# A graph network's two edge loops: more buffers, and count items of 4 destinations by 196 low parts

## The chip, the cores and the metric

One core of a Trainium2 chip runs the whole program. The metric is the device time of one execution in microseconds. The engines are TensorE (PE, with its weight loads as PEld), VectorE (DVE), ScalarE (ACT), GpSimd (POOL) and SyncE (SP). ACT, POOL and SP also issue transfers (DMAs).

## The reference

Four graph layers run on 6250 nodes of 64 features and 200000 edges that are sorted by destination. Each is of the form `x = x + layer(relu(layernorm(x)))`. What matters here:

```
# layer 0: attention over the edges of each destination
g = leaky_relu(xl[src] + xr[dst] + edge_attr_16 @ W_e, 0.2)
ex = exp(einsum(g, att) - segment_max(dst))
out = segment_sum(xl[src] * ex / denom[dst], dst)
# layer 1: four steps of neigh = segment_sum(emb[col], row)
# layer 2: messages of the edges
Y = relu(concat(H[src], edge_attr_64) @ M_W.T + M_b);  Z = segment_sum(Y, dst)
# layer 3: two hops of h = segment_sum(norm * h[row], col)
```

Layers 1 and 3 need no edge data, so they are computed with the dense count matrix A (how many edges go from each node to each node), of 6272 x 6272 bf16.

## The kernel before

The edges lie in 1568 chunks of 128. The stages run one after the other: constants and segment ends, the node table and one-hot counts of sources, `item_columns`, `edge_loop`, the combine of layer 0, layer 1 (which reads A), `sum_chunks` for layer 2 (which also transposes A), and layer 3 (which reads the transposed A).

**Items and A.** The destinations are cut into windows of `WIN` = 8. A window of A is a tile of 128 rows (8 destinations by `HI` = 16 high parts of the source) and `LO` = 392 columns (the low parts). An item is one chunk inside one window. With NW = 784 windows there are 1568 + 784 - 1 = 2351 items, in `CH` = 2 lanes of `CI` = 1176. `item_columns` makes the columns for them: `IT` = 19 tiles of 128 items. It compares 1568 keys for each tile (L1437), gathers the rows of the chunks (L1420 and L1422, two gathers for each tile), and then works on rows of 19 x 128 = 2432 elements.

**The edge loop** (`edge_loop`) has 28 turns of `SL` = 8 steps, and a step holds `GQ` = 7 chunks. In one step:

- POOL gathers 7 x 128 rows of the node table with 7 indirect DMAs (L562). It waits for the messages of eight steps ago, because `gl` has 56 chunks.
- DVE makes the 0/1 matrix `S` (L665) from `dall`, the destinations spread over all partitions. In seven of the eight steps it then makes for each lane `ohv` (L674) and `ohl` (L677), the one-hot forms of `CJ` = 6 items. It goes on with the logits of the step before (L685 to L692), a softmax in steps 1 and 5, messages in steps 2 and 6.
- PE does two matmuls for each item: L578 forms the count tile, and L581 adds what the item before it in the lane left in `acc`, scaled by whether both lie in the same window. Between items it does the expansions (L597) and sums (L619).
- ACT copies each item's tile from PSUM to one of `CR` = 6 buffers `acc` of its lane (L802). It first waits until the store of the item that had this buffer has landed (`s_st`). On the same queue it issues the loads of `dall` (L759), `ea` and `xe` (L751, L752).
- SP stores `acc` to A (L543), once for each item, in order, the two lanes in turn. It first reads the target row from `g.flush` with a register load (L541). The row lies out of bounds unless the item is the last of its window, and `bounds_check="skip_entire_dma"` drops the store then. So each turn has 84 items, of which about 28 (784 windows in 28 turns) are stored.

`dall` has two buffers, loaded one step ahead; `o`, from which the sums of 28 chunks are stored, has one.

**The sum loop** (`sum_chunks`) has 98 steps of two groups of 8 chunks. POOL gathers the 8 chunks of a group with 8 indirect DMAs (L1035), DVE makes `S` (L953) and adds the gathered rows to PE's product (L959), ACT applies the relu, PE sums, and ACT stores. All buffers are in pairs, one for each group of a step.

Of the kernel before, what the change touches and what calls it, by code (L numbers as in the profile page):

```python
# [7 lines left out]
I32 = mybir.dt.int32  # L8
# [20 lines left out]
WIN = 8  # L29
# [6 lines left out]
CI = 1176  # L36
CJ = 6
CB = 7
CR = 6
# [407 lines left out]
def edge_loop(nc, g):  # L447
# [7 lines left out]
    with Stage(nc, "att") as st:  # L455
# [41 lines left out]
        dall = [st.sb(f"dall{k}", [P, GQ, P], I32) for k in range(2)]  # L497
# [12 lines left out]
        o = st.sb("o", [P, GB, W0 + HEADS])  # L510
# [12 lines left out]
        s_ends, s_out = st.sem("ends"), st.sem("out")  # L523
        s_ix = [st.sem(f"ix{s}") for s in range(R)]
        s_dall = [st.sem(f"dall{k}") for k in range(2)]
# [8 lines left out]
        with st.block() as block:  # L534
# [35 lines left out]
            def _(pe):  # L570
                def item(i, t, c, m):
# [9 lines left out]
                    nc.tensor.matmul(pc[c][m % 2][:, 0:LO], ohv[c][h][:, m, :, 1], acc[c][(m - 1) % CR][:, :],  # L581
# [42 lines left out]
                def turn(i):  # L624
                    for t in range(SL):
# [5 lines left out]
                        for m in range(CJ):  # L631
# [5 lines left out]
                            expand(t, m)  # L637
                            if m == CJ - 1:
                                expand(t, GQ - 1)
# [16 lines left out]
            def _(dve):  # L656
                v = nc.vector

                def same(i, t):
                    s, k = divmod(t, NQ)  # L660
                    n = i * SL + t
                    if not known(n, SL):
                        dve.wait_ge(s_sum, n + (1 - SL))
                    dve.wait_ge(s_dall[k % 2], i * (16 * SL // 2) + (16 * (t // 2) + 16))
                    v.tensor_tensor(S[s][:, k * GQ:(k + 1) * GQ, :], dall[k % 2][:, :, :],  # L665
                                    spread(dst[:, bass.ds(i * (R * GB) + t * GQ, GQ)].unsqueeze(2), [P, GQ, P]),
                                    ALU.is_equal).then_inc(s_S, 1)
# [77 lines left out]
            def _(act):  # L745
# [9 lines left out]
                def load_dst(n, k):  # L755
                    c0 = n * GQ
                    if not known(n, 2):
                        act.wait_ge(s_S, n + (-1))
                    act.dma_start(dall[k % 2][:, :, :].rearrange("p g e -> p (g e)"),  # L759
                                  g.d["dst"][bass.ds(c0 * P, GQ * P)].partition_broadcast(P)).then_inc(s_dall[k % 2], 16)  # L760
# [17 lines left out]
                def by_edge(b):  # L778
# [4 lines left out]
                    wait_reuse(act, s_out, b * 16)  # L783
# [4 lines left out]
                    nc.scalar.activation(o[:, :, W0:W0 + HEADS], topb, ACT.Copy).then_inc(s_top, 1)  # L788

                def keep_sums(b, q):  # L790
                    act.wait_ge(s_sum, b * NQ + (q + 1))
                    nc.scalar.activation(o[:, q * GQ:(q + 1) * GQ, 0:W0],  # L792
                                         pm[:, 0:GQ * W0].rearrange("p (c w) -> p c w", w=W0), ACT.Copy).then_inc(s_ev, 1)
                    if q == NQ - 1:
                        act.wait_ge(s_ev, b * NQ + NQ)
                        act.wait_ge(s_top, b + 1)
                        act.dma_start(g.tot0[:, bass.ds(b * GB, GB), :], o[:, :, :]).then_inc(s_out, 16)

                def count(i, t, c, m):
                    wait_reuse(act, s_st[c][m], i * (16 * CB) + 16 * t)  # L800
                    act.wait_ge(s_mm[c], i * (CB * CJ) + (t * CJ + m + 1))
                    nc.scalar.activation(acc[c][m][:, :], pc[c][m % 2][:, 0:LO], ACT.Copy).then_inc(s_acc[c], 1)  # L802

                def turn(i):
                    if known(i, 1):
# [3 lines left out]
                        load_dst(0, 0)  # L809
                        for n in range(3):  # L810
                            load_group(n, n, 0, 0)
                    final = isinstance(i, int) and i == TURNS - 1
                    for t in range(SL):
# [3 lines left out]
                        if not (final and t == SL - 1):  # L817
                            load_dst(i * SL + (t + 1), k + 1)
                        if k == 2 and first:
                            weights(b - 1)  # L820
                        for m in range(CJ):
# [5 lines left out]
                            if k == 2 and first and m == 2:  # L827
                                by_edge(b - 1)
# [4 lines left out]
                            if k == 3 and first and m in (2, 5):  # L833
                                keep_sums(b - 1, m // 3)
                            if k < 2 and second and m == 3:
                                keep_sums(b - 2, 2 + k)

                turns(act, TURNS, turn)
                keep_sums(LAST - 1, 2)
                keep_sums(LAST - 1, 3)  # L840
                weights(LAST)
                by_edge(LAST)
                for q in range(NQ):
                    keep_sums(LAST, q)
                act.wait_ge(s_out, 16 * NBT)
# [19 lines left out]
def sum_chunks(nc, g, name, wb):  # L865


    with Stage(nc, name) as st:
        R = 2
# [8 lines left out]
        ixs = [st.sb(f"ixs{s}", [P, G], I32) for s in range(R)]  # L878
        dall = [st.sb(f"dall{s}", [P, G, P], I32) for s in range(R)]
        ea = [st.sb(f"ea{s}", [D, G * P]) for s in range(R)]  # L880
        S = [st.sb(f"S{s}", [P, G, P]) for s in range(R)]
        gl = [st.sb(f"gl{s}", [P, G, D]) for s in range(R)]
        t1 = [st.sb(f"t1{s}", [P, G, D]) for s in range(R)]
        msg = [st.sb(f"msg{s}", [P, G, D]) for s in range(R)]
        o = [st.sb(f"o{s}", [P, G, D]) for s in range(R)]
# [6 lines left out]
        s_da, s_S, s_msg, s_mm, s_ev, s_out, s_a, s_st = (  # L892
            [st.sem(f"{k}{s}") for s in range(R)] for k in ("da", "S", "msg", "mm", "ev", "out", "a", "st"))
        s_ea, s_ix, s_mb, s_t1 = ([st.sem(f"{k}{s}") for s in range(R)] for k in ("ea", "ix", "mb", "t1"))
        s_gl = [st.gather_sem(g, f"gl{s}") for s in range(R)]
# [29 lines left out]
        with st.block() as block:  # L925

            @block.sync
            def _(sp):
                def body(u, dt, b, n, h):
# [4 lines left out]
                    for s in range(R):  # L934
                        c0 = u * (R * G) + s * G
                        wait_reuse(sp, s_gl[s], u * (16 * G))
                        sp.dma_start(ixs[s][:, :], g.d["src_cols"][:, bass.ds(c0, G)]).then_inc(s_ix[s], 16)
                        wait_reuse(sp, s_S[s], u)
                        sp.dma_start(dall[s][:, :, :].rearrange("p g e -> p (g e)"),
                                     g.d["dst"][bass.ds(c0 * P, G * P)].partition_broadcast(P)).then_inc(s_da[s], 16)  # L940
                        wait_reuse(sp, s_mb[s], u)
                        sp.dma_start(ea[s][:, :], g.d["ea64T"][:, bass.ds(c0 * P, G * P)]).then_inc(s_ea[s], 16)
# [4 lines left out]
            def _(dve):  # L947
                def body(u, dt, b, n, h):
                    for s in range(R):
                        c0 = u * (R * G) + s * G  # L950
                        wait_reuse(dve, s_mm[s], u)
                        dve.wait_ge(s_da[s], u * 16 + 16)
                        nc.vector.tensor_tensor(  # L953
                            S[s][:, :, :], dall[s][:, :, :],
                            spread(dst[:, bass.ds(c0, G)].unsqueeze(2), [P, G, P]), ALU.is_equal)\
                            .then_inc(s_S[s], 1)
                        dve.wait_ge(s_mb[s], u + 1)
                        dve.wait_ge(s_gl[s], u * (16 * G) + 16 * G)
                        nc.vector.tensor_tensor(t1[s][:, :, :], pb[s][:, :, :], gl[s][:, :, :], ALU.add)\  # L959
# [5 lines left out]
            def _(pe):  # L965
                def body(u, dt, b, n, h):
                    for s in range(R):
                        wait_reuse(pe, s_t1[s], u)
                        pe.wait_ge(s_ea[s], u * 16 + 16)
                        for j in range(G):  # L970
                            mm = nc.tensor.matmul(pb[s][:, j, :], ea[s][:, j * P:(j + 1) * P], wbs[:, :],  # L971
# [12 lines left out]
                    for s in range(R):  # L984
                        wait_reuse(pe, s_ev[s], u)
                        pe.wait_ge(s_S[s], u + 1)
                        pe.wait_ge(s_msg[s], u + 1)
                        for j in range(G):
                            mm = nc.tensor.matmul(pm[s][:, j, :], S[s][:, j, :], msg[s][:, j, :], start=True, stop=True)  # L989
# [5 lines left out]
            def _(act):  # L995
                def body(u, dt, b, n, h):
# [12 lines left out]
                    for s in range(R):  # L1009
                        wait_reuse(act, s_mm[s], u)  # L1010
                        act.wait_ge(s_t1[s], u + 1)
                        nc.scalar.activation(msg[s][:, :, :], t1[s][:, :, :], ACT.Relu).then_inc(s_msg[s], 1)  # L1012
                    for s in range(R):
                        c0 = u * (R * G) + s * G
                        wait_reuse(act, s_out[s], u * 16)
                        act.wait_ge(s_mm[s], u + 1)
                        nc.scalar.activation(o[s][:, :, :], pm[s][:, :, :], ACT.Copy).then_inc(s_ev[s], 1)
                        act.wait_ge(s_ev[s], u + 1)
                        act.dma_start(tot_rows(g, c0), o[s][:, :, :]).then_inc(s_out[s], 16)

                steps(act, body)
                for s in range(R):
                    act.wait_ge(s_out[s], 16 * (NG // R))
# [1032 lines left out]
```

## Time and profile before

| | us |
|---|---|
| median of 3 runs | 7029.53 (7010.7 to 7030.91) |
| the profiled execution | 7044.12 (span of the core 7042.3) |
| edge loop, first gather to last | 711.9 to 3155 |
| layer 1 and what lies around it | 3157 to 4241 |
| sum loop, first gather to last | 4241.9 to 6319 |
| item columns | 558.2 to 701.6 |

In a stage where one engine is never idle without a reason of its own, that engine sets the pace; the idle time before its instructions tells which it is. The queue rows of SP (`SPq`) are instructions that issue transfers and are not counted as busy.

### The profile page before, as it was taken

The numbers are of one execution on the slowest core, as the hardware profiler recorded it, in microseconds if no ns is written. First come the engines' busy times: TensorE is split into PE (matmuls) and PEld (weight loads), VectorE is DVE, ScalarE is ACT, GpSimd is POOL, SyncE is SP. The second block draws the span as 40 slices with busy tenths as digits, with TensorE's granted clock in tenths as the row PEclk, the third lists the DMA queues.
The fourth block names the chain that finished last, engine by engine and source line by source line (L and its number), as shares of the span: only waits on it lengthen the run. The fifth ranks groups of instructions, "written<-read, shape, count | busy, mean of one in ns | idle before, by whom it ended". The sixth has DMA issues, their size and how long they took to land. (4 is left out here: it accounts for less than half of the span.)

```text
span 7042.3 us, 115532 instructions
## 1 busy us (share of the span) xinstructions
PE 4960.3 (70%) x35142; PEld 4213.8 (60%) x35142; DVE 3134.5 (45%) x3916; ACT 1792.4 (25%) x3844; POOL 3964.7 (56%) x3496
## 2 busy tenths in 40 slices
PE   0041788888888888881299976777877777770698
PEld 0040455555555555551299976777777777770698
DVE  2585777777777777771722121111111111112422
ACT  0000455555555555540000002222222222220000
POOL 0273788888888888875000006777777777765000
PEclk9955888888888888885599985555555555555898
DMA  7011555555555555551299956666666666651795
GB/s 315 19 33 47 138 148 153 147 147 150 147 147 146 149 146 150 147 139 36 76 368 364 366 182 194 194 204 197 201 196 196 206 197 205 199 175 28 285 387 233
DMA packets 661030, 1260.27 MB, mean 179 GB/s; under 512 B 173453, under 2 KB 467662, under 8 KB 635160
## 3 DMA queue, kind: packets, MB, share of 16 engines
q1 hardware_dynamic: 382552, 725.95, 30.1%
q10 hardware_dynamic: 166656, 412.78, 17.3%
q0 software_dynamic: 111424, 117.64, 9.0%
q14 instruction: 319, 2.61, 0.1%
q8 instruction: 79, 1.29, 0.1%
HBM read 926.24 MB, written 487.07 MB: 201 GB/s over the span
## 5 line engine op out<-in xcount | busy, mean ns | idle before, releaser
L562 POOL DMA_INDIRECT att_gl<-tab_l,att_ix x1568 | 1966.1, 1254 | 487.4 <-issue 462.8
L1035 POOL DMA_INDIRECT sum_gl<-tab_l,sum_ixs x1568 | 1562.5, 996 | 563.4 <-issue 497.4
L802 ACT ACTIVATE att_acc<-att_pc 128x392 bf16<-128x392 f32 x2352 | 1085.5, 496 | 1420.6 <-PE att_pc L581 1269.7
L578 PE MATMUL att_pc<-att_ohl,att_ohv 128*128 128x392 bf16 x2352 | 857.7, 365 | 290.2 <-DVE att_ohl L677 289.8
L989 PE MATMUL sum_pm<-sum_msg,sum_S 128*128 128x64 f32 x3136 | 678.4, 409 | 456.3 <-ACT sum_msg L1012 456.2
L581 PE MATMUL att_pc<-att_acc,att_ohv 128*128 128x392 bf16 x2352 | 848.7, 361 | 163.9 <-ACT att_acc L802 157.0
L989 PEld LDWEIGHTS sum_pm<-sum_msg,sum_S 128*128 128x128 f32 x3136 | 651.5, 317 | 489.8 <-issue 489.8
L959 DVE TENSOR_TENSOR sum_t<-sum_pb,sum_gl 128x512 f32<-128x512 f32 x196 | 135.6, 692 | 1668.8 <-DMA sum_gl<-tab_l,sum_ixs 1441.2
L971 PE MATMUL sum_pb<-sum_wbs,sum_ea 64*128 64x64 f32 x3136 | 694.5, 419 | 25.5 <-DMA sum_ea<-in_ea64T 25.5
L971 PEld LDWEIGHTS sum_pb<-sum_wbs,sum_ea 64*128 64x128 f32 x3136 | 676.1, 329 | 37.1 <-DMA sum_ea<-in_ea64T 25.7
L597 PEld LDWEIGHTS att_pl<-att_xe,att_S 128*128 128x128 f32 x3136 | 578.7, 207 | 158.0 <-issue 135.1
L1646 PE MATMUL l_pn<-l_E,l_a 128*128 128x192 bf16 x7203 | 603.3, 246 | 12.0 <-DVE l_E L1517 12.0
L1646 PEld LDWEIGHTS l_pn<-l_E,l_a 128*128 128x128 bf16 x7203 | 595.7, 98 | 14.0 <-issue 12.2
L578 PEld LDWEIGHTS att_pc<-att_ohl,att_ohv 128*128 128x128 bf16 x2352 | 306.2, 130 | 414.9 <-DVE att_ohl L677 304.2
L581 PEld LDWEIGHTS att_pc<-att_acc,att_ohv 128*128 128x128 bf16 x2352 | 243.7, 104 | 497.2 <-ACT att_acc L802 432.2
L677 DVE TENSOR_TENSOR att_ohl<-att_c_lo,cnt_lo 128x2352 bf16<-128x2352 f16 x392 | 539.3, 1376 | 0.0
L619 PE MATMUL att_pm<-att_msg,att_S 128*128 128x69 f32 x3136 | 519.3, 316 | 14.5 <-ACT att_o L792 10.7
L597 PE MATMUL att_pl<-att_xe,att_S 128*128 128x64 f32 x3136 | 527.9, 265 | 0.0
L219 POOL MEMSET tab_hT<- 1x6272 f32 x2 | 10.6, 5318 | 891.2 <-POOLq L209 891.2
L1002 ACT ACTIVATE sum_at<-sum_pt 128x512 bf16<-128x512 f32 (+1 forms) x637 | 306.8, 594 | 739.8 <-PE sum_pt L981 739.8
L619 PEld LDWEIGHTS att_pm<-att_msg,att_S 128*128 128x128 f32 x3136 | 477.0, 230 | 21.3 <-issue 17.2
L1881 PE MATMUL l_pn<-l_E,l_at 128*128 128x192 bf16 x4802 | 404.4, 248 | 57.8 <-DVE l_E L1517 57.8
(310 smaller groups left out, 5360.1 us busy)
## 6 DMA issues: line engine op xcount, KB each, us to landing
A<-att_acc SPq DMA_DIRECT2D x2352, 98.0 KB
l_a<-A SPq DMA_DIRECT2D x147, 1568.0 KB, 8.9
l_at<-AT SPq DMA_DIRECT2D x98, 1568.0 KB, 8.5
att_dall<-in_dst ACTq DMA_DIRECT2D x224, 448.0 KB
sum_dall<-in_dst SPq DMA_DIRECT2D x196, 512.0 KB, 5.0
sum_a<-A SPq DMA_DIRECT2D x49, 1568.0 KB, 9.9
AT<-sum_at ACTq DMA_DIRECT2D x49, 1568.0 KB, 7.1
tot<-att_o ACTq DMA_DIRECT2D x56, 1022.0 KB
```

The source lines that it names most:

```text
L562: nc.gpsimd.indirect_dma_start(out=gl[s][:, c, :], out_offset=None, in_=g.tab_l, in_offset=bass.IndirectOffsetOnAxis(ap=ix[s][:, c:c + 1], ...
L578: nc.tensor.matmul(pc[c][m % 2][:, 0:LO], ohv[c][h][:, m, :, 0], ohl[c][h][:, m // 2, :, m % 2], start=True, stop=False)
L581: nc.tensor.matmul(pc[c][m % 2][:, 0:LO], ohv[c][h][:, m, :, 1], acc[c][(m - 1) % CR][:, :], start=False, stop=True).then_inc(s_mm[c], 1)
L597: mm = nc.tensor.matmul(pl[k % 2][:, j * D:(j + 1) * D], S[t // NQ][:, k * GQ + j, :], xe[k][:, j, :], start=False, stop=j == GQ - 1, skip ...
L619: mm = nc.tensor.matmul(pm[:, j * W0:(j + 1) * W0], S[s][:, q * GQ + j, :], msg[:, q * GQ + j, :], start=True, stop=True)
L677: v.tensor_tensor(ohl[c][h][:, :, :, :], spread(c_lo2[:, :, :].unsqueeze(1), [P, CJ // 2, LO, 2]), spread(g.lo[:, bass.ds(n0, CJ)].rearran ...
L802: nc.scalar.activation(acc[c][m][:, :], pc[c][m % 2][:, 0:LO], ACT.Copy).then_inc(s_acc[c], 1)
L971: mm = nc.tensor.matmul(pb[s][:, j, :], ea[s][:, j * P:(j + 1) * P], wbs[:, :], start=True, stop=True)
L989: mm = nc.tensor.matmul(pm[s][:, j, :], S[s][:, j, :], msg[s][:, j, :], start=True, stop=True)
L1035: nc.gpsimd.indirect_dma_start(out=gl[s][:, j, :], out_offset=None, in_=g.tab_l, in_offset=bass.IndirectOffsetOnAxis(ap=ixs[s][:, j:j + 1] ...
L1646: mm = nc.tensor.matmul(pn[k][q // 2][:, q % 2 * 3 * D:(q % 2 + 1) * 3 * D], a[c][:, t, q * P:(q + 1) * P], E3[p % 2][:, c * PIECE + t, :] ...
L1881: mm = nc.tensor.matmul(pn[s][:, 0:3 * D], at[s][:, q * P:(q + 1) * P], E3[hop][:, q, :], start=(q == 0), stop=(q == NT - 1))
```

## The change

- `WIN` = 4: `HI` = 32, `LO` = 196, NW = 1568. There are 3135 items, in two lanes of `CI` = 1568, `CJ` = 8 for each lane and step, so 112 items in a turn (before: 84). `IT` = 25. A has the same bytes in the same places; each window is stored as 128 rows of 392 bytes (before: 784 bytes).
- `acc` has `CR` = 8 buffers a lane.
- In the edge loop `dall` has 4 buffers, loaded three steps ahead, and `o` has 2.
- In the sum loop the buffers in SBUF are in fours (`RB` = 4), and the waits for their reuse look two steps back instead of one. The PSUM tiles stay in pairs.

```
-WIN = 8
+WIN = 4
-CI = 1176
-CJ = 6
+CI = 1568
+CJ = 8
-CR = 6
+CR = 8
...
-        dall = [st.sb(f"dall{k}", [P, GQ, P], I32) for k in range(2)]
+        dall = [st.sb(f"dall{k}", [P, GQ, P], I32) for k in range(NQ)]
-        o = st.sb("o", [P, GB, W0 + HEADS])
+        o = [st.sb(f"o{s}", [P, GB, W0 + HEADS]) for s in range(R)]
...
                 def load_dst(n, k):
-                    if not known(n, 2):
-                        act.wait_ge(s_S, n + (-1))
+                    if not known(n, NQ):
+                        act.wait_ge(s_S, n + (1 - NQ))
...
                 def count(i, t, c, m):
-                    wait_reuse(act, s_st[c][m], i * (16 * CB) + 16 * t)
+                    n, times = t * CJ + m, CB * CJ // CR
+                    wait_reuse(act, s_st[c][n % CR], i * (16 * times) + 16 * (n // CR))
...
-                        if not (final and t == SL - 1):
-                            load_dst(i * SL + (t + 1), k + 1)
+                        if not (final and t + 3 >= SL):
+                            load_dst(i * SL + (t + 3), (k + 3) % NQ)
...
-        R = 2
+        R, RB = 2, 4
...
                     for s in range(R):
-                        wait_reuse(pool, s_t1[s], u)
-                        pool.wait_ge(s_ix[s], u * 16 + 16)
+                        q = h * R + s
+                        wait_earlier(pool, s_t1[s], u)
+                        pool.wait_ge(s_ix[q], dt * 16 + 16)
```

SP's instructions, at the start of the edge loop, before (`cnt_flush` holds the target rows, `ISA` is the wait for ACT's copy):

```order
L541 TENSOR_LOAD cnt_flush
L543 ISA [waits att_acc0]
L543 DMA A<-att_acc_0 128x392
L541 TENSOR_LOAD cnt_flush
L543 ISA [waits att_acc1]
L543 DMA A<-att_acc_0 128x392
```

The same after:

```order
L542 TENSOR_LOAD cnt_flush
L544 ISA [waits att_acc0]
L544 DMA A<-att_acc_0 128x196
L542 TENSOR_LOAD cnt_flush
L544 ISA [waits att_acc1]
L544 DMA A<-att_acc_0 128x196
```

The three instructions of an item are the same with half the columns; a step has 16 such triples instead of 12.

ACT's instructions around the end of step 1 of the first turn, before (`att_mm` is PE's count of items, `att_st` the landing of a store):

```order
L802 ACTIVATE att_acc_5<-att_pc_1 128x392 [waits att_mm0,att_st0_5]
L802 ACTIVATE att_acc_5<-att_pc_1 128x392 [waits att_mm1,att_st1_5]
L759 DMA att_dall<-in_dst 128x896 [waits att_S]
L802 ACTIVATE att_acc_0<-att_pc_0 128x392 [waits att_mm0,att_st0_0]
L802 ACTIVATE att_acc_0<-att_pc_0 128x392 [waits att_mm1,att_st1_0]
```

After:

```order
L803 ACTIVATE att_acc_6<-att_pc_0 128x196 [waits att_mm0,att_st0_6]
L803 ACTIVATE att_acc_6<-att_pc_0 128x196 [waits att_mm1,att_st1_6]
L803 ACTIVATE att_acc_7<-att_pc_1 128x196 [waits att_mm0,att_st0_7]
L803 ACTIVATE att_acc_7<-att_pc_1 128x196 [waits att_mm1,att_st1_7]
L759 DMA att_dall<-in_dst 128x896 [waits att_S]
```

The load of `dall` stands at the same place, behind 16 copies instead of 12, and is for a step two later; each copy still waits for the landing of the store that last used its buffer, now 16 items back instead of 12.

DVE's instructions of the first step, before:

```order
L665 TENSOR_TENSOR att_S<-att_dall,att_dst 128x896
L674 TENSOR_TENSOR att_ohv_0<-att_c_row,cnt_vals 128x1536
L677 TENSOR_TENSOR att_ohl_0<-att_c_lo,cnt_lo 128x2352
L674 TENSOR_TENSOR att_ohv_0<-att_c_row,cnt_vals 128x1536
L677 TENSOR_TENSOR att_ohl_0<-att_c_lo,cnt_lo 128x2352
```

After:

```order
L665 TENSOR_TENSOR att_S<-att_dall,att_dst 128x896
L674 TENSOR_TENSOR att_ohv_0<-att_c_row,cnt_vals 128x2048
L677 TENSOR_TENSOR att_ohl_0<-att_c_lo,cnt_lo 128x1568
L674 TENSOR_TENSOR att_ohv_0<-att_c_row,cnt_vals 128x2048
L677 TENSOR_TENSOR att_ohl_0<-att_c_lo,cnt_lo 128x1568
```

Nothing moves; the first of each pair grows by a third and the second shrinks by a third.

## Rows read from the trace of the kernel before

**Rows 1.** Busy time by stretch: edge loop, sum loop, item columns; first its columns.
```profile
core 0: us, PE busy (x) PEld busy (x) DVE busy (x) ACT busy (x) POOL busy (x), PEclk, DMA share, GB/s
711.00:3157.00 2446.00, 2015.00 (x11502) 1374.51 (x11503) 1854.67 (x2396) 1240.70 (x2790) 1966.11 (x1568) 0.87 0.53 147
4241.00:6320.00 2079.00, 1626.38 (x8651) 1570.07 (x8652) 360.24 (x391) 531.66 (x1026) 1562.47 (x1568) 0.52 0.64 198
558.00:701.60 143.60, 8.18 (x38) 6.08 (x38) 74.39 (x73) 0.00 (x0) 37.46 (x40) 0.52 0.17 49
```

**Rows 2.** The page's groups of the two gather trains (busy, mean | idle before).
```profile
L562 POOL DMA_INDIRECT att_gl<-tab_l,att_ix x1568 | 1966.1, 1254 | 487.4 <-issue 462.8
L1035 POOL DMA_INDIRECT sum_gl<-tab_l,sum_ixs x1568 | 1562.5, 996 | 563.4 <-issue 497.4
```

**Rows 3.** Waits in the edge and sum loops: us in total, times, longest.
```profile
DVE att_S L665 <- DMA att_dall<-in_dst: 90.0, 63, 8.5
POOL att_gl L562 <- DMA att_ix<-in_src_cols: 13.1, 12, 9.7
...
POOL sum_gl L1035 <- DMA sum_ixs<-in_src_cols: 52.6, 14, 48.7
```

**Rows 4.** Timeline of one step, DVE and POOL: start us, us, engine, line.
```profile
1514.39 0.94 POOL L562 DMA_INDIRECT att_gl<-tab_l,att_ix  x1 [0.30 <-issue]
...
1515.38 1.09 DVE L665 TENSOR_TENSOR att_S<-att_dall,att_dst 128x896 f32<-128x896 int32 x1
...
1515.63 1.67 POOL L562 DMA_INDIRECT att_gl<-tab_l,att_ix  x1 [0.30 <-issue]
...
1516.39 0.95 DVE L674 TENSOR_TENSOR att_ohv<-att_c_row,cnt_vals 128x1536 bf16<-128x1536 f16 x1
...
1517.26 1.38 DVE L677 TENSOR_TENSOR att_ohl<-att_c_lo,cnt_lo 128x2352 bf16<-128x2352 f16 x1
...
1517.60 1.85 POOL L562 DMA_INDIRECT att_gl<-tab_l,att_ix  x1 [0.30 <-issue]
```

**Rows 5.** SP's queue in the edge loop: its stores, and its wait.
```profile
721.95 2426.99 SPq L543 DMA_DIRECT2D A<-att_acc  x2352
...
SPq L543 <- ACT att_acc L802: 465.8, 295, 13.1
```

**Rows 6.** SP's queue: four stores one by one, and five in a row.
```profile
1214.00 0.07 SPq L543 DMA_DIRECT2D A<-att_acc  x1
...
1214.65 0.34 SPq L543 DMA_DIRECT2D A<-att_acc  x1
...
1215.62 0.34 SPq L543 DMA_DIRECT2D A<-att_acc  x1
...
1216.53 0.08 SPq L543 DMA_DIRECT2D A<-att_acc  x1
...
2558.12 2.82 SPq L543 DMA_DIRECT2D A<-att_acc  x5
```

**Rows 7.** Groups by line: operations of the edge loop, and one of layer 1.
```profile
L802 ACT ACTIVATE att_acc<-att_pc 128x392 bf16<-128x392 f32 x2352 | 1085.5, 496 | 1420.6 <-PE att_pc L581 1269.7 <-issue 114.9 <-ACT att_o L792 18.1
...
L685 DVE TENSOR_TENSOR att_t<-att_pl,att_gl 128x448 f32<-128x448 f32 x224 | 139.1, 621 | 201.4 <-DMA att_gl<-tab_l,att_ix 119.3 <-PE att_pl L597 76.8 <-issue 4.4
...
L1646 PE MATMUL l_pn<-l_E,l_a 128*128 128x192 bf16 x7203 | 603.3, 246 | 12.0 <-DVE l_E L1517 12.0
...
L677 DVE TENSOR_TENSOR att_ohl<-att_c_lo,cnt_lo 128x2352 bf16<-128x2352 f16 x392 | 539.3, 1376 | 0.0
...
L674 DVE TENSOR_TENSOR att_ohv<-att_c_row,cnt_vals 128x1536 bf16<-128x1536 f16 x392 | 373.9, 954 | 0.0
```

**Rows 8.** Groups by line in the item columns.
```profile
L1437 DVE TENSOR_SCALAR_CACHE_REDUCE items_junk<-items_key,items_item 128x1568 f32<-128x1568 f32 x19 | 35.1, 1846 | 0.7
```

**Rows 9.** Transfers from 1100 to 2500 us: one queue, and one load (us to landing).
```profile
q1 hardware_dynamic: 64654, 45.09, 10.1%
...
att_xe<-xe ACTq DMA_DIRECT2D x129, 224.0 KB, 2.8
```

More of the change, by code:

```diff
@@ L522, in edge_loop @@
             "S", "pl", "t1", "L", "LT", "sub", "exp", "back", "xb", "exm", "msg", "sum", "ev", "top"))
-        s_ends, s_out = st.sem("ends"), st.sem("out")
+        s_ends = st.sem("ends")
+        s_out = [st.sem(f"out{s}") for s in range(R)]
         s_ix = [st.sem(f"ix{s}") for s in range(R)]
-        s_dall = [st.sem(f"dall{k}") for k in range(2)]
+        s_dall = [st.sem(f"dall{k}") for k in range(NQ)]
         s_ea, s_xe = ([st.sem(f"{k}{q}") for q in range(NQ)] for k in ("ea", "xe"))
@@ L833, in turn @@
                             if k == 3 and first and m in (2, 5):
-                                keep_sums(b - 1, m // 3)
+                                keep_sums(b - 1, 1 - s, m // 3)
                             if k < 2 and second and m == 3:
-                                keep_sums(b - 2, 2 + k)
+                                keep_sums(b - 2, s, 2 + k)
                 turns(act, TURNS, turn)
-                keep_sums(LAST - 1, 2)
-                keep_sums(LAST - 1, 3)
+                keep_sums(LAST - 1, 0, 2)
+                keep_sums(LAST - 1, 0, 3)
                 weights(LAST)
-                by_edge(LAST)
+                by_edge(LAST, 1, TURNS - 1)
                 for q in range(NQ):
-                    keep_sums(LAST, q)
-                act.wait_ge(s_out, 16 * NBT)
+                    keep_sums(LAST, 1, q)
+                for s in range(R):
+                    act.wait_ge(s_out[s], 16 * TURNS)
         old = st.sb("old", [P, LO], BF16)
@@ L877, in sum_chunks @@
         eye = st.sb("eye", [P, P], BF16)
[L878 to L885, printed above, removed]
+        ixs = [st.sb(f"ixs{s}", [P, G], I32) for s in range(RB)]
+        dall = [st.sb(f"dall{s}", [P, G, P], I32) for s in range(RB)]
+        ea = [st.sb(f"ea{s}", [D, G * P]) for s in range(RB)]
+        S = [st.sb(f"S{s}", [P, G, P]) for s in range(RB)]
+        gl = [st.sb(f"gl{s}", [P, G, D]) for s in range(RB)]
+        t1 = [st.sb(f"t1{s}", [P, G, D]) for s in range(RB)]
+        msg = [st.sb(f"msg{s}", [P, G, D]) for s in range(RB)]
+        o = [st.sb(f"o{s}", [P, G, D]) for s in range(RB)]
         a = [st.sb(f"a{s}", [P, NP], BF16) for s in range(R)]
@@ L891, in sum_chunks, with wait_earlier @@
         s_c, s_k, s_one, s_go, s_tp, s_tv = (st.sem(k) for k in ("c", "k", "one", "go", "tp", "tv"))
[L892 to L895, printed above, removed]
+        s_msg, s_mm, s_ev, s_a, s_st, s_mb, s_t1 = (
+            [st.sem(f"{k}{s}") for s in range(R)] for k in ("msg", "mm", "ev", "a", "st", "mb", "t1"))
+        s_da, s_S, s_out, s_ea, s_ix = ([st.sem(f"{k}{s}") for s in range(RB)] for k in ("da", "S", "out", "ea", "ix"))
+        s_gl = [st.gather_sem(g, f"gl{s}") for s in range(RB)]
+        def wait_earlier(eng, sem, u):
+            if not (isinstance(u, int) and u < 2):
+                eng.wait_ge(sem, u - 1)
         Arows = g.A[0:NP * HI, :].rearrange("(n h) l -> n (h l)", h=HI)
@@ L1400, in item_columns @@
         end = st.sb("end", [1, 2])
+        NB = len(range(0, IT, 4))
         pt = [st.ps(f"pt{k}", [P, 4, P]) for k in range(2)]
```

106 lines of the change are left out of this document (55 added, 51 removed).

## The prediction

> **What bounds the kernel now.** I read the busy time by stretch first. The edge loop takes 2446 us and the sum loop 2079 us of the 7042 us span; no engine is over 83% busy in either [rows 1]. So the next view is what stands in front of the gathers of the two loops. In the edge loop POOL is busy 1966 us and idle 487 us, and 463 us of the idle time is "issue", 0.30 us in front of each of 1568 gathers: together the whole stage [rows 2]. Only the first gather really waits (9.7 us, its indices) [rows 3]. The sum loop reads the same way: 1563 us busy and 497 us of issue, and of the 66 us that are left 48.7 us are the wait before the first gather [rows 2, 3]. POOL's gather train sets the pace of both loops, and never for want of a buffer.
>
> A gather takes 0.94 us, and the next starts 1.24 us after it; 1568 of them would take 1950 us. In the edge loop their mean is 1.25 us instead of 0.94, that is 486 us more [rows 2]. The timeline shows where: the gather that starts at 1515.63, inside DVE's L665, takes 1.67 us and ends 0.94 us after L674 has begun; the one at 1517.60, inside L677 (1.38 us), takes 1.85 us [rows 4]. A gather that begins while DVE runs one of these two-input operations waits for its end.
>
> Then I looked at the engine that no busy column shows, SP's queue. Its 2352 stores stretch over 2427 us, and it waited for ACT's copies 466 us of that [rows 5]. So SP works 1961 us, 0.83 us an item: 70 of the 87 us of a turn. Single stores show two kinds [rows 6]: after a short one (0.07 us, the row lies out of bounds and nothing is sent) the next follows 0.65 us later (five in a row need 0.69 us each); after a real one (0.34 us) it takes 0.97 and 0.91 us, of which I take 0.94. The rest of each cycle is the register load, the arithmetic and the wait instruction, which no buffer shortens.
>
> **The change part by part.**
>
> *SP's stores.* Items go from 2352 to 3136. The windows go from 784 to 1568 and each is stored once, so all 784 new items are real stores: 1568 short and 1568 real. SP's work becomes 1961 + 784 x 0.94 = 2698 us, or 96.4 us a turn. POOL needs 87 us a turn at most. **SP's queue becomes the bound of the edge loop.** From below: if the 1961 us hold some waiting that the view does not count, every cycle is as short as in the bursts, 1568 x (0.67 + 0.94) = 2524 us. From above: every short cycle 0.75 us and every real one 1.01 us, which is what 1961 us over 1568 short and 784 real ones gives if the gap between the kinds is 0.26 us: 2760 us. I take 2700, near the measured mean. Does SP ever idle then? An item can be made when the store 16 items back has landed. The nearest row for a landing is 2.8 us for another transfer [rows 9], some 3.5 items; so about 11 items, 9 us, may lie ready when no new ones are made, in the step without items and before the next one-hots are there. That gap is about four logits operations of 0.62 us [rows 7], 2.5, + `S` 1.1 [rows 4] + one pair of one-hots 2.2 (below) + the first matmuls and copy, some 0.9 = 6.7 us. SP bridges it, and I count nothing here. The store train is now 2427 us long, so it grows by 273 us.
>
> *The end of the loop.* Today the last gather (3155) comes 6 us after the last store, and the last step's work follows it. After, the gathers are long done and the last step, without items, runs while SP empties its backlog. I take 12 us off (between 0 and 15).
>
> *Item columns.* The compares go from 19 to 25, 6 x 1.89 us = 11.3 us (1.85 us each [rows 8] and its read-out). Twelve more gathers cost 12 x 1.25 = 15.0 us. DVE's other work there is 74.4 - 35.1 - 1.6 = 37.7 us [rows 1, 8], nearly all on rows that grow from 2432 to 3200 elements: + 32%, 12 us. All of it is one chain with nothing beside it: + 38 us, to which a little goes for longer transfers: + 39.
>
> *Work in the edge loop that SP's pace now covers.* DVE's one-hots: 0.52 ns an element between L674 and L677 [rows 7], so `ohv` goes from 0.95 to 1.22 us and `ohl` from 1.38 to 0.97, a pair from 2.33 to 2.19 us. One gather passes for each pair, so the gather train would shorten by 2 x 0.14 us in each of 196 steps, 55 us, less a few cases where the phase turns against it: 42 us. Nothing of it shows while SP sets the pace. PE has 32 matmuls of 196 columns a step instead of 24 of 392: L1646, of 192 columns, comes every 603.3/7203 = 0.084 us [rows 7], so 2.7 us instead of 4. ACT has 16 copies instead of 12 of half the size; between 0.34 and 0.50 us each (0.50 is today's [rows 7]), 5.5 to 8 us a step, under SP's 13.8.
>
> *More buffers.* `dall` ahead by three steps removes DVE's 90 us of waits [rows 3]; the second `o`, at most a few. DVE is not the bound, neither before nor after: 0. In the sum loop the four buffers could give back only the 17 us that POOL waited after its first gather [rows 2, 3], and these are parts of the 0.3 us issue gaps: 0. `S` could meet the gathers in another phase; today's 1568 x (0.996 - 0.944) = 82 us of such waiting may become 60 to 110. I take 0.
>
> *What a page says against the change.* Stores fall from 784 to 392 bytes a row. Today 64654 packets of this queue take 10.1% of the 16 transfer engines [rows 9], 0.035 us a packet; twice as many of the same price make it 20%, on top of the 53% of the stage [rows 1]. The Trainium skill (DMA: Bandwidth & Descriptors, Specifications) says that transfers below 512 bytes do a read-modify-write. If that doubled the price of a packet, the share would be 40% and the stage at 83%, still not the bound; the sum stays as it is.
>
> **The sum.** + 273 - 12 + 39 = + 300 us. The profiled execution took 7044.1 us, so 7344 us in its terms; it lies 15 us above the median of 7029.5, to which I apply the same difference: **7330 us**, 4.3% slower.
>
> **The rivals.**
>
> *POOL keeps the pace.* SP's cycles would have to shrink to 85 us for 112 items, 0.76 us on average, for instance if much of the 1961 us were hidden waiting, or if a real store of half-size rows cost no more than a short one. Against it: short and real cycles are seen back to back at 0.65 and 0.94, mean 0.80 even in bursts, which is 89 us. For it: nothing in the busy table points to SP. Then the edge loop gains the 42 us and the item columns cost 39: 7029.5 - 3 = 7027 us, no change. The Trainium skill (GPSIMD Engine Reference, its table) says that GpSimd shares its SBUF interfaces with DVE instructions that have two SBUF inputs. The trace agrees [rows 4], and by that rule alone this would be the outcome. Below the range by far, so it decides the sign: the point is 0.76 us an item.
>
> *SP's pace with holes.* ACT's copies wait for landings, and behind them on ACT's queue stand the loads, `by_edge` and the sums' copies, for which PE waits before it makes the next items. PE's granted clock matters too: its mean is 0.87 now, and 0.52 in the sum loop where PE is idler [rows 1]; fewer columns a step make it idler here, and more stretches at the lower of its two levels, 1.2 GHz, lengthen the way to the next item. If a gap in production outlasts the 9 us of backlog by 4 us once a turn, that adds 28 x 4 = 112 us: 7440 us.
>
> *The buffers do what they say and pay.* They remove waits of DVE and SP only, where nothing ends late. Even if all 17 us in the sum loop and 3 us in the edge loop came back with POOL at the pace, it would be 7007 us, 0.3% faster than now. I give it the few cases in which the first rival holds and DVE's phases also turn out well.
>
> **How the numbers follow.** Forecast (SP's queue binds, no holes) 0.72; SP with holes 0.15; POOL keeps the pace 0.08; with a gain by the buffers besides 0.05. The range reaches from SP's bursts, 2524 us of stores (+ 97 - 12 + 39 = + 124, 7154), halfway up because a mean is rarely all bursts: 7210, to the rival with holes, 7440. The rivals with POOL at the pace are left out. A measurement of this kernel tells about 0.3% (21 us) from no change: faster by more 0.05, within it 0.07, slower 0.88.
>
> **What would show it.** The SP queue should show 3136 stores over about 2700 us, with under 50 us waited for ACT, where it was 466. POOL's gathers should now wait for messages (L714), some 250 us. ACT's copies should wait for no engine that is late, but for landings. The item columns should take 182 us instead of 143. The sum loop should stay at 2079 us within 30 us. It would be wrong if SP still waits for ACT by hundreds of us (then holes, or POOL), or if a real store's cycle is not 0.94 us.

## The result, and the profile after

The changed kernel takes **7334.8 us** (median, 7320.5 to 7340.4) beside 7030.2 us of the kernel before: a ratio of 1.0431, 95% interval 1.0413 to 1.0448, 304.6 us slower. The forecast was 7330 us. The profiled execution of after has a span of 7331.8 us beside 7042.3 of before, 289.5 us more, and all terms below are of these two spans.

First the busy time of the same three stretches, in the columns of [rows 1] (lines of after are numbered up to 15 higher):

```profile
747.00:3476.00 2729.00, 2240.89 (x13016) 1746.01 (x13016) 1799.17 (x2392) 1120.29 (x3566) 1892.36 (x1568) 0.70 0.54 132
4532.00:6610.00 2078.00, 1645.44 (x8738) 1582.75 (x8736) 362.91 (x400) 529.01 (x1026) 1562.35 (x1568) 0.52 0.66 200
558.00:738.00 180.00, 9.17 (x50) 6.63 (x50) 95.74 (x89) 0.00 (x0) 47.46 (x52) 0.53 0.15 50
```

The edge loop is 283 us longer while DVE, ACT and POOL each have less to do in it than before. PE is busy 226 us longer, at a mean clock of 0.70 instead of 0.87, and its share of the stage stays at 82%. The busy columns don't say what got worse. SP's queue does; first its stores (start, length of the whole train), then its wait, to be held against [rows 5]:

```profile
757.36 2728.63 SPq L544 DMA_DIRECT2D A<-att_acc  x3136
```
```profile
SPq L544 <- ACT att_acc L803: 18.8, 9, 10.6
```

Before, SP waited 466 us of 2427 for the copies; now it waits 19 us of 2729, 14 of them in the first 50 us of the loop. It works nearly all the time, 2710 us, and the other engines end up waiting for it. These are the gather trains of after, as in [rows 2], and then the waits behind them:

```profile
L563 POOL DMA_INDIRECT att_gl<-tab_l,att_ix x1568 | 1892.4, 1207 | 844.6 <-issue 468.5
L1049 POOL DMA_INDIRECT sum_gl<-tab_l,sum_ixs x1568 | 1562.3, 996 | 522.2 <-issue 477.7
```
```profile
POOL att_gl L563 <- DVE att_msg L714: 364.0, 51, 12.6
```
```profile
ACT att_acc L803 <- DMA A<-att_acc: 441.6, 382, 3.6
```
```profile
DVE att_msg L714 <- ACT att_xb L785: 338.8, 55, 8.9
...
DVE att_S L665 <- DMA att_dall<-in_dst: 7.8, 1, 7.8
```

The rows make a chain from the queue back to the gathers. ACT's copies wait 442 us for landed stores. Behind the copies on ACT's queue stands `by_edge`, so DVE's messages wait 339 us for `xb`. POOL may not overwrite gathered rows before the messages are made, and waits 364 us. DVE's wait for `dall`, 90.0 us in [rows 3], is 7.8 us: the buffers did that, and it shows nowhere in the loop's length.

### The profile page after: what moved, and what is told of

It reads as the page before. It is cut to its first block and busy times, and to the rows that moved or that the text cites. A ratio compares the mean times of both kernels' runs of the same rounds, so it can differ in the third digit from the quotient of the medians.

```text
span 7331.8 us, 124756 instructions
## 1 busy us (share of the span) xinstructions
PE 5198.6 (71%) x36722; PEld 4588.8 (63%) x36722; DVE 3099.5 (42%) x3932; ACT 1672.2 (23%) x4628; POOL 3900.7 (53%) x3508
## 5 line engine op out<-in xcount | busy, mean ns | idle before, releaser
L1049 POOL DMA_INDIRECT sum_gl<-tab_l,sum_ixs x1568 | 1562.3, 996 | 522.2 <-issue 477.7
L803 ACT ACTIVATE att_acc<-att_pc 128x196 bf16<-128x196 f32 x3136 | 966.1, 333 | 1836.9 <-PE att_pc L582 1155.3
L582 PE MATMUL att_pc<-att_acc,att_ohv 128*128 128x196 bf16 x3136 | 928.5, 311 | 406.9 <-ACT att_acc L803 390.6
L579 PE MATMUL att_pc<-att_ohl,att_ohv 128*128 128x196 bf16 x3136 | 932.7, 312 | 114.1 <-DVE att_ohl L677 113.9
L582 PEld LDWEIGHTS att_pc<-att_acc,att_ohv 128*128 128x128 bf16 x3136 | 364.3, 116 | 707.5 <-ACT att_acc L803 628.1
L598 PEld LDWEIGHTS att_pl<-att_xe,att_S 128*128 128x128 f32 x3136 | 693.1, 266 | 154.9 <-issue 146.8
L598 PE MATMUL att_pl<-att_xe,att_S 128*128 128x64 f32 x3136 | 723.6, 327 | 0.0
L620 PE MATMUL att_pm<-att_msg,att_S 128*128 128x69 f32 x3136 | 596.5, 348 | 9.9 <-ACT att_o L792 8.6
L579 PEld LDWEIGHTS att_pc<-att_ohl,att_ohv 128*128 128x128 bf16 x3136 | 485.0, 155 | 150.5 <-DVE att_ohl L677 125.2
L620 PEld LDWEIGHTS att_pm<-att_msg,att_S 128*128 128x128 f32 x3136 | 554.4, 263 | 14.1 <-issue 9.5
L674 DVE TENSOR_TENSOR att_ohv<-att_c_row,cnt_vals 128x2048 bf16<-128x2048 f16 x392 | 477.9, 1219 | 0.0
```

The costliest lines, as they stand in the source:

```text
L579: nc.tensor.matmul(pc[c][m % 2][:, 0:LO], ohv[c][h][:, m, :, 0], ohl[c][h][:, m // 2, :, m % 2], start=True, stop=False)
L598: mm = nc.tensor.matmul(pl[k % 2][:, j * D:(j + 1) * D], S[t // NQ][:, k * GQ + j, :], xe[k][:, j, :], start=False, stop=j == GQ - 1, skip ...
L620: mm = nc.tensor.matmul(pm[:, j * W0:(j + 1) * W0], S[s][:, q * GQ + j, :], msg[:, q * GQ + j, :], start=True, stop=True)
L674: v.tensor_tensor(ohv[c][h][:, :, :, :], spread(c_row2[:, :, :].unsqueeze(1), [P, CJ, P, 2]), spread(g.vals[:, bass.ds(n0, CJ), :].unsquee ...
L803: nc.scalar.activation(acc[c][n % CR][:, :], pc[c][m % 2][:, 0:LO], ACT.Copy).then_inc(s_acc[c], 1)
L1049: nc.gpsimd.indirect_dma_start(out=gl[q][:, j, :], out_offset=None, in_=g.tab_l, in_offset=bass.IndirectOffsetOnAxis(ap=ixs[q][:, j:j + 1] ...
```

## The experiments

Each kernel was timed beside the kernel before on the same chip; a ratio has its 95% interval behind it. "Train" is the time from the first to the last store or gather of a loop in the profiled execution.

**Each half of the change alone.** First the buffers, with the old item sizes:

```diff
-WIN, CI, CJ, CR = 4, 1568, 8, 8
+WIN, CI, CJ, CR = 8, 1176, 6, 6
```

> The changed kernel with the old items (8 destinations, 392 low parts, 2352 items), so only the buffers of both loops are changed. Theory of the forecast, mended by the profile of the changed kernel: the buffers do nothing in the edge loop (2427 us of stores, 2446 us of gathers, within 10 us), and the 37 us that the sum loop became shorter come from its buffers alone, because GpSimd's 13 pauses of up to 4.7 us in that loop go. That gives 7030 - 37 = about 6993 us. Rival: the pauses or their absence hang on something else in the changed kernel, the sum loop stays at 2076 us and the time at 7030. A third: the buffers move DVE's phases in the edge loop, by up to 30 us either way.

Measured: 7022.1 us, ratio 0.9981 (0.9969 to 0.9992), 13 to 15 us less. That is less than half of the 37 us expected. Sum loop: the gather train is 2041.0 us instead of 2076.3, as expected. Edge loop: 2459.5 instead of 2442.9, since the gathers meet DVE's operations in another phase (503 us above 0.944 us each, instead of 486). The third possibility took half of the gain back.

Then the items alone, on the kernel before:

> The kernel before with the new items alone (4 destinations, 196 low parts, 3136 items), no buffers added. Theory: SyncE's queue of stores sets the pace of the edge loop with the new items, 2729 us of stores as in the changed kernel, since DVE's waits for dall lay beside it: 7335 + 37 (what the buffers gave in the sum loop) = about 7372 us; item columns 182 us, store train 2700 to 2740 us. Rival: two buffers for dall, with more to wait for, make holes of their own: 7390 or more. A second rival: the buffers caused a part of the slowdown, then it lies under 7350.

Measured: 7378.0 us, ratio 1.0483 (1.0462 to 1.0505). Store train and wait:

```profile
757.82 2740.63 SPq L543 DMA_DIRECT2D A<-att_acc  x3136
```
```profile
SPq L543 <- ACT att_acc L801: 22.0, 10, 10.9
```

The item sizes make the whole loss, and SP's queue is full here too. (The eight buffers `acc` of a lane come with the items in this kernel; no run has them apart.) The other buffers are no part of the loss: they hide some 40 us of it, nearly all in another loop. In this one DVE waits 214 us for `dall` without them, and the store train is only 12 us longer.

**Taking SP's work away from the changed kernel.** Nothing is left out; four rows come with one load:

```diff
-    row = sp.value_load(g.flush[0:1, bass.ds(i * (CB * CJ) + (c * CI + m), 1)])
+    if m % 4 == 0:
+        rows = [<one load of 4 values> for c in range(CH)]
+    row = rows[c][m % 4]
```

> The changed kernel, with the rows of four items of a lane read into registers by one load instead of by four; stores, waits and everything else are the same. Theory: SyncE's instructions set the pace. A load and the arithmetic ahead of it take 0.27 + 0.09 us; three of four go, 3136 x 0.75 x 0.36 = 847 us less if a load of four costs what a load of one costs. SyncE's work falls from 2710 to about 1860 us, under the 2385 us that the gathers need, so these set the pace again: 7335 - 2729 + 2385 = about 6990 us, and SyncE waits for ScalarE's copies some 450 us or more. If a load of four values costs as much as four, only the arithmetic goes, 190 us: 7145 us. Rival (the stores themselves, their landings at 392 bytes a row, or the production of items set the pace): 7335 us, nothing changes.

Measured: 6989.7 us, ratio 0.9936 (0.9914 to 0.9957). Same stores, same bytes, 345 us less than the changed kernel:

```profile
758.46 2384.13 SPq L548 DMA_DIRECT2D A<-att_acc  x3136
```
```profile
SPq L548 <- ACT att_acc L807: 555.1, 457, 10.4
```
```profile
ACT att_acc L807 <- DMA A<-att_acc: 2.2, 2, 1.1
```
```profile
L567 POOL DMA_INDIRECT att_gl<-tab_l,att_ix x1568 | 1918.8, 1224 | 488.1 <-issue 461.0
```

SP works 2384 - 555 = 1829 us instead of 2710, 0.37 us less for each of the 2352 loads that are gone, and POOL's gathers run through again. This speaks against every account in which landings, rows of 392 bytes or the making of items set the pace: stores, rows and items are the same here. (TensorE's mean granted clock is 0.78 in this loop, beside 0.70 in the changed kernel with the same matmuls; it did not set the pace there, since SP hardly waited for items.) ACT's 442 us for landings were a consequence of the full queue and fell to 2.

**Adding SP's work to the kernel before**, in two doses:

```diff
     row = sp.value_load(g.flush[0:1, bass.ds(i * (CB * CJ) + (c * CI + m), 1)])
+    again = sp.value_load(<the same>)          # one dose: if c == 0 and m % 2 == 0
+    row = again + again - row
```

> The kernel before, in which SyncE reads the row of every second item of lane 0 (588 of the 2352) once more and makes the row from both, which gives the same row. Theory: a load with its arithmetic costs 0.36 to 0.42 us and the two additions 0.14, some 0.52 us; 588 x 0.52 = 306 us, so SyncE's work grows from 1961 to about 2270 us and stays under the 2427 us that the gathers set: no change, 7030 to 7045 us, and the wait for ScalarE's copies falls from 466 to about 160 us. Rival: the slack isn't usable (each delay of a store delays the items and the loads behind them): +100 us or more.

> The same with every item: 2352 x 0.52 = 1223 us more, SyncE's work about 3180 us, 750 us above the pace of the gathers: 7030 + 750 = about 7780 us, waits for ScalarE's copies near 0. Rival: instructions of SyncE's queue run beside its transfers and the time grows by less than 300 us.

Measured: 7029.8 us, ratio 0.9991 (0.9977 to 1.0005), for every fourth item; 7445.3 us, ratio 1.0587 (1.0553 to 1.0621), for each. The trains and waits of the two:

```profile
719.17 2415.12 SPq L546 DMA_DIRECT2D A<-att_acc  x2352
```
```profile
SPq L546 <- ACT att_acc L805: 239.4, 157, 12.1
```
```profile
728.01 2829.34 SPq L545 DMA_DIRECT2D A<-att_acc  x2352
```
```profile
SPq L545 <- ACT att_acc L804: 16.4, 7, 11.2
```

With the small dose SP works 2176 us, 215 more than before, and the time stands still: the wait for the copies pays. With the full dose it works 2813 us, 852 more, and the train grows by 402. Each load with its additions costs 215/588 = 0.366 and 852/2352 = 0.362 us; both doses and the kernel with fewer loads (0.375) agree. I had set 0.52, of which 0.14 for the two additions, so instead of 750 us there are 407, and the time lies 335 us under the 7780 expected; which part was set too high these runs don't tell. The form of the answer (nothing, until SP's work passes the 2430 to 2440 us of the gathers, and all of it afterwards) is what the theory said.

**What holds the gathers.** On the kernel of buffers alone, `ohl` is written in two instructions:

```diff
-v.tensor_tensor(ohl[c][h][:, :, :, :], ...).then_inc(s_oh[c], 1)
+for r0, r1 in ((0, LO // 2), (LO // 2, LO)):
+    w = v.tensor_tensor(ohl[c][h][:, :, r0:r1, :], ...)
+w.then_inc(s_oh[c], 1)
```

> The kernel of buffers alone with each ohl one-hot (1.38 us) written by two DVE instructions of half the low parts. Theory: a gather that begins while a DVE operation with two SBUF inputs runs is held to the end of that one operation. 319 us of the gathers' 486 us above 0.944 us each were caught in this line, 0.81 us for each of 392; in pieces of 0.72 us the mean is about 0.3 us: 392 x 0.5 = 150 to 190 us less in the edge loop, against 392 x 0.06 us more on DVE that nobody waits for: about 6993 - 170 = 6825 us. Rival: the hold passes from one piece to the next that follows at once: 6993 to 7010 us. SyncE's stores, 1961 us of work, must not become the bound above 2240 us.

Measured: 6937.0 us, ratio 0.9856 (0.9829 to 0.9883). The group of the gathers, and POOL's new wait:

```profile
L563 POOL DMA_INDIRECT att_gl<-tab_l,att_ix x1568 | 1725.8, 1101 | 654.8 <-issue 472.4
```
```profile
POOL att_gl L563 <- DVE att_msg L718: 172.1, 50, 6.6
```

The timeline shows one gather that starts inside the first half:

```profile
1518.75 1.45 DVE L679 TENSOR_TENSOR att_ohl<-att_c_lo,cnt_lo 128x1176 bf16<-128x1176 f16 x2
1519.09 1.25 POOL L563 DMA_INDIRECT att_gl<-tab_l,att_ix  x1 [0.30 <-issue]
```

It takes 1.25 us, 0.31 more than a free one; held to the end of both halves, at 1520.20, it would have taken some 1.9 us. All gathers are busy 1725.8 us instead of 1982.8, 257 us less: more than forecast, so a gather is held to the end of one instruction, and gets in between two that follow each other. The whole trace says so: each of the 382 gathers that begin inside a half takes longer than 0.944 us by what is left of that half, less 0.13 us, to within 0.02 us; in the kernel before, each of the 386 that begin in `ohl` does so by what is left of the whole instruction. And of the 82 gathers of the kernel before that begin inside L959, which has one of its two inputs in PSUM, none takes longer. But the train is only 90 us shorter, and the time lies 112 us above the 6825 expected. POOL now waits 172 us for messages, which cost it 12 us before, in pieces of at most 0.3 us.

The same halves, for both one-hots, on the changed kernel with few loads:

> The changed kernel with rows read four at a time and with both one-hots of each lane written in two halves (ohv 1.22 us, ohl 0.97 us before). Theory: gathers pace the edge loop there (2407 us), and a gather is held only to the end of the half in which it begins: the 254 us caught in ohl and 49 in ohv fall to about 100 together, the gathers to about 1720 us of busy time, 2195 us with the issue gaps. But then the chain of DVE, TensorE and ScalarE through the messages ends late, as in the split kernel of buffers alone, where GpSimd waited 172 us for messages; with matmuls and copies of 196 columns it is shorter: about 2300 us of edge loop, 6990 - 100 = about 6890 us. Rival: that chain is no shorter, GpSimd waits for messages what the split saves over the first 57 us, and the time stays at 6935 us, that of the split kernel.

Measured: 6959.9 us, ratio 0.9894 (0.9870 to 0.9918). The theory's 6890 us were wrong; it is the rival's outcome, at a time 25 us above the rival's and 23 above the split on the old items, whose item columns are shorter. Here too POOL waits 171 us for messages, and the gather train is 2360 us, beside 2370 in the kernel above. DVE waits less for `xb` (85 us instead of 132) and more for PE's product (177 instead of 127). So POOL's wait for messages is no shorter with smaller matmuls and copies, and with `ohv` in halves besides; which of these does what was not tried.

**That way itself.** In the split kernel, TensorE's transposes (`back`) and ACT's copies of them (`by_edge`) move ahead of the items of their step:

```diff
+if k == 2 and first: back(b - 1)        # TensorE, ahead of the step's items
 for m in range(CJ):
     ...
-    if k == 2 and m == 1 and first: back(b - 1)
```

(and the like on ACT, `by_edge` from m == 2 to right behind `weights`).

> The split kernel of buffers alone, in which TensorE's two transposes that bring the softmax weights back, and ScalarE's copies of them (xb), stand ahead of the items of their step instead of after one or two of them. Theory: with the gathers shorter, the round DVE softmax, ScalarE, TensorE, ScalarE, DVE messages ends late: DVE waited 132 us for xb and GpSimd 172 us for messages. TensorE waits for one-hots there anyway. The 132 us go, of which half turns up elsewhere: edge loop 2370 - 60 = 2310 us, 6937 - 60 = about 6875 us. Rival: TensorE's items are then later by what the transposes cost, DVE waits for its S or pl instead, and the time stays at 6937.

Measured: 6798.6 us, ratio 0.9674 (0.9657 to 0.9691), twice the gain expected. The rows before and behind the messages:

```profile
DVE att_msg L718 <- ACT att_xb L789: 1.6, 1, 1.6
```
```profile
POOL att_gl L563 <- DVE att_msg L718: 2.1, 7, 0.3
```

Both waits, 132 and 172 us in the split kernel, are gone, and nothing of them turned up ahead of the gathers, where half was expected: the gather train went from 2370 to 2227 us, of which 1750 are gathers and 472 their issue gaps. POOL sets the pace again.

Then more splits: all of `ohv`, `ohl` and both loops' `S` in halves; and, apart from it, only the sum loop's `S`:

> The same, and ohv and S of the edge loop and S of the sum loop are written by two instructions each, too. Theory: a gather is held to the end of one operation only. Sum loop: the gathers' 82 us above 0.944 us each fall to about 30, 2041 - 50 = 1990 us. Edge loop: 64 us were caught in ohv and 74 in S, half of it goes, but DVE gets 0.06 us for each of 616 more instructions: 0 to -20 us. Together 6875 - 65 = about 6810 us. Rival: in the sum loop the hold isn't what paces (the landings do), and it stays at 2041: 6875 us.

> The kernel with the transposes ahead, with S of the sum loop alone written by two instructions; ohv and S of the edge loop are whole again. Theory: splits pay where the gathers set the pace and cost nothing else. In the run with all splits the sum loop took 1995 us instead of 2039, and the edge loop lost 40 us in which GpSimd waited for messages 71 us. Here the sum loop takes 1995 us and the edge loop 2227 us as in the kernel with the transposes ahead: 6799 - 44 = about 6755 us. Rival: the 40 us of the edge loop are of that execution and not of the splits: then both give the same time within 10 us, 6786.

Measured: 6786.4 us, ratio 0.9666 (0.9635 to 0.9696), and **6745.5 us, ratio 0.9589 (0.9576 to 0.9602)**, the fastest of all. The sum loop's gathers in the latter:

```profile
L1053 POOL DMA_INDIRECT sum_gl<-tab_l,sum_ixs x1568 | 1516.1, 967 | 523.2 <-issue 477.6
```

46 us less than in [rows 2], and the train 1992.7 us. The edge loop of the two kernels differs by 40 us (2267 and 2227): with all splits, POOL waits 71 us for messages. The splits of `ohv` and `S` in the edge loop saved 28 us of gathers and brought 71 us of waiting for messages; that of the sum loop saved its 46 us and brought none. Which of the two in the edge loop costs was not tried.

**The 37 us of the sum loop.** Before, the train has 13 pauses, one every 112 gathers, each of 2.0 to 4.7 us, 37 us in all over the usual gaps. The timeline shows one (start, length, and the idle time ahead in brackets):

```profile
4536.36 0.94 POOL L1035 DMA_INDIRECT sum_gl<-tab_l,sum_ixs  x1 [0.30 <-issue]
...
4541.97 0.94 POOL L1035 DMA_INDIRECT sum_gl<-tab_l,sum_ixs  x1 [4.66 <-issue]
```

Each ends 1.01 us after a t1 (L959) has ended, so I took POOL's wait for t1 for the cause, and put the early form back into the kernel of buffers alone:

```diff
-wait_earlier(pool, s_t1[s], u)
+wait_reuse(pool, s_t1[s], u)
```

> The kernel of buffers alone, with one line of the sum loop changed: before each group of 8 gathers GpSimd waits again for the last t1 of its half (as in the kernel before), not for the one before that; four buffers stay. Theory: the 13 pauses of 2.0 or 4.5 us come from this wait, which stands ahead of the gathers and is looked at early by GpSimd's sequencer; they come back: sum loop 2041 + 37 = 2078 us, 7022 + 37 = about 7059 us. Rival: the pauses came from two buffers elsewhere (indices, S, output), and the loop stays at 2041 us and the time at 7022.

Measured: 7021.9 us, ratio 0.9982 (0.9970 to 0.9994), a train of 2041.0 us and no pause. That theory fell. Then four buffers for the indices alone, on the kernel before:

```diff
-ixs = [st.sb(f"ixs{s}", [P, G], I32) for s in range(R)]
+ixs = [st.sb(f"ixs{s}", [P, G], I32) for s in range(2 * R)]
```

> The kernel before with one thing changed: the sum loop's indices (16 KB of SBUF in all) have four buffers instead of two, so that they are loaded a group earlier; everything else keeps two. Theory, after the run in which GpSimd's wait for t1 made no difference: the 13 pauses are waits for the indices of the following group, whose load is issued only when a gather group has landed (SyncE's load starts 1.64 us before the pause ends, each time). They go: sum loop 2076 - 37 = about 2040 us, 7035 - 37 = about 6998 us beside 7035 of before. Rival: they come from two buffers of the gathered rows, S or the outputs, and stay: sum loop 2077 us, no change.

Measured: 7021.0 us, ratio 0.9982 (0.9968 to 0.9995). This fell as well: the pauses are all there, now 59 us (up to 7.0), and the train is 10 us shorter only because the gathers met `S` less (51 us instead of 82). What the pauses wait for **stays open**. The traces show two things that neither theory explains. Every pause stands behind the first gather of a group (the one at 4536.36 above), where the program has no wait of POOL; both waits that I changed stand ahead of it. And every pause ends 1.71 us after DVE begins the t1 of the group before, in the kernel before as in the one with four index buffers, where those t1 mostly come later and the pauses are mostly longer. The cause lies in what else differs between two and four buffers (gathered rows and their semaphores, `S`, `dall`, `ea`, t1, msg, o, or the waits of SP, DVE and ACT that look two steps back), none of which was tried by itself.

## Why the forecast held, point by point

- **SP's stores, forecast + 273, measured + 301.6.** The mechanism and nearly the price: work 2710 us for 2698 forecast, that is 749/784 = 0.955 us for a real store where I took 0.94. From one store to the next the median is 0.97 us behind a real and 0.71 us behind a short one, in both kernels alike: a store of half-size rows costs the queue what it did. The other part is the 19 us that SP waits after all. I had set the train equal to the work; 14 of the 19 us fall in the first 50 us of the loop.
- **The end of the loop, - 12, measured - 4.3** (last store to the first gather of the next stage: 51.8 and 47.5 us). The last gather now starts 12 us before the last store ends, where it started 6 us after it; why this gave back no more, no run shows.
- **Item columns, + 39, measured + 36.8** (start of the first edge gather: 711.9 and 748.7 us).
- **Sum loop, 0, measured - 37.2.** The term of the sum that was mis-sized. I had read the bound of 17 us from POOL's waits, but the pauses are booked as issue. [rows 2] did show it: 1567 gaps of the usual length make 477.7 us, which is what after has, while the idle time behind the first gather is 563.4 - 48.7 = 514.7 us before. So the sentence that POOL never waits for want of a buffer, and the 0 that stood on it, were wrong by 37 us. Seven more us went between the loops (- 5.4) and ahead of the first store (- 1.4).
- **The sum.** 301.6 - 4.3 + 36.8 - 37.2 - 5.4 - 1.4 - 0.6 = 289.5 us. That the forecast's 300 came within 11 us is luck in part, since two misses, + 29 on the stores and - 37 on the sum loop, are of opposite signs; the largest term was right to a tenth.
- **Buffers in the edge loop, 0.** Right: dall's 90 us went, and the loop alone got 17 us longer by phase, nothing of which shows under SP's pace.
- **Work that SP's pace covers.** The 42 us that lighter one-hots should give the gathers are seen where SP's work was taken away: the train is 2396 us there, beside 2443 of before and 2460 of the buffers alone.
- **The rival "POOL keeps the pace"** did not come, since SP works 0.86 us an item and not 0.76. Its condition was right: with loads read by fours it is 0.58 us, and POOL does keep the pace, at 6990 us where 7027 was worked out. The difference is the sum loop's 37.
- **The rival with holes.** TensorE's mean granted clock did fall, from 0.87 to 0.70 of its full speed in the edge loop (0.78 with few loads, where the same work takes less time); SP's 19 us of waits, 5 of them behind the first 50 us, say that the queue hardly ran dry by it.
- **PE's items.** I had 2.7 us a step for the 32 matmuls instead of 4. Their two lines are busy 932.7 and 928.5 us in the profile after (311 ns each), 9.5 us a step, where the 24 of before were busy 857.7 and 848.7 us, 8.7 a step. The price of L1646, a long row of matmuls of 192 columns, did not carry over. It cost nothing here, as PE stays ahead of SP.
- **Stores of 392 bytes.** From 1100 to 2500 us the queue of [rows 9] now has 114480 packets in 11.4% of the engines' time, 0.022 us a packet beside 0.035 before: neither the same price nor the doubled one that I set beside the sentence of the Trainium skill (DMA: Bandwidth & Descriptors, Specifications) on transfers below 512 bytes. A byte of this queue costs a quarter more than in the larger packets. The kernel with few loads sends the same stores in 2384 us, with the transfer engines 64% busy, beside 54% after and 53% before, so they do not bound it.
- **What was to be seen:** POOL's wait for messages is 364 us, not 250: the difference is mostly that the gather train is 27 us longer than the 2700 I gave the stores, and that the gathers in it are 74 us shorter (1892 us instead of 1966). The sum loop moved by 37 us, more than the 30 allowed. SP's stores and waits and the item columns (180 us, 182 said) came as said. ACT's copies do wait for landings, and for PE too, whose items in turn wait for copies.
- **Two readings of the prediction are off** without effect on the sum: the gather at 1515.63 ends 0.91 us after L674 has begun, not 0.94, and 7210 lies a third of the way from 7154 to the forecast and not halfway.

## What to carry to other kernels

A queue that only issues DMAs has a price for each instruction, and no busy column shows it: take its train, subtract what it waited, and divide by the items. Here that number (0.83 us) decided a change that left DVE, ACT and POOL with less to do. When a wait goes away and the time stays, look for the one behind it: splitting an instruction saved 257 us of gathers, and most of it arrived only when the transposes that the messages waited for had been moved too.

## What was not expected of the hardware

- One register load brings four values for about the price of one: 0.375 us gone for each load saved, with two lanes of 1568 rows read by 784 loads. The load itself takes 0.27 us for one value and 0.30 us for four (medians).
- A gather held by a DVE operation with two SBUF inputs is let in between two such operations that stand back to back: caught in `ohl`, it was held 0.83 us on average in one instruction of 1.38 us, and 0.21 us in two of 1.45 us together. The Trainium skill (GPSIMD Engine Reference, Specifications) says that GpSimd shares its SBUF interfaces with DVE instructions that have two SBUF inputs, and these traces agree; how long one holds, and that the end of an instruction is enough, comes from these runs.
- POOL pauses every 112 gathers where the sum loop has two buffers of everything (or of everything but the indices), and not where it has four; each pause stands behind the first gather of a group, and the cause is not settled.
